# Layer one's normalised x made in phase one and kept in device memory in long rows

**Trace summary.** How to read it: one execution, slowest core, us unless ns; L and a number is a source line. 1 busy time by engine, 2 the same in 40 slices (tenths; PEclk the granted TensorE clock), 3 DMA queues, 4 the chain that set the end, 5 groups by cost and what they waited for, 6 DMA issues and landing times. The chain is left out here.

```text
span 1479.1 us, 34144 instructions
## 1 busy us (share of the span) xinstructions
PE 1077.6 (73%) x11785; PEld 855.3 (58%) x11787; DVE 1051.6 (71%) x3854; ACT 688.5 (47%) x1821; POOL 896.8 (61%) x905
## 2 busy tenths in 40 slices
PE   2109999999968958869745776676767576765967
PEld 1106656566648948859624555555556455645967
DVE  4799999999955645633436887878788787845342
ACT  5009999999925616316123443433434343422010
POOL 2118877777777777775047777777777777730000
PEclk9959999999976968959755887877677788856989
DMA  1502222222222400000023332333333243240001
GB/s 42 115 5 22 27 27 28 29 26 27 25 55 49 132 8 8 6 7 3 1 45 68 76 74 60 74 77 67 67 75 70 60 73 74 65 110 10 2 1 23
DMA packets 206007, 67.15 MB, mean 45 GB/s; under 512 B 183017, under 2 KB 188317, under 8 KB 205497
## 3 DMA queue, kind: packets, MB, share of 16 engines
q1 hardware_dynamic: 175449, 47.92, 15.5%
q0 software_dynamic: 27776, 16.30, 8.0%
q10 hardware_dynamic: 2614, 0.75, 0.2%
HBM read 55.15 MB, written 11.79 MB: 45 GB/s over the span
## 5 line engine op out<-in xcount | busy, mean ns | idle before, releaser
L697 POOL DMA_INDIRECT AT<-msgsrc,tail x425 | 416.9, 981 | 193.8 <-issue 128.3
L676 POOL DMA_INDIRECT records_by_cell<-tail x420 | 449.5, 1070 | 127.9 <-issue 127.9
L1107 PE MATMUL psum<-arena,AT 125*128 125x192 bf16 x3125 | 266.3, 250 | 30.4 <-ACTq L394 29.8
L1107 PEld LDWEIGHTS psum<-arena,AT 125*128 125x128 bf16 x3125 | 264.3, 100 | 32.5 <-ACTq L394 30.2
L1469 DVE TENSOR_SCALAR arena<-arena 128x500 bf16<-128x500 f16 x808 | 253.3, 352 | 0.2
L1025 PE MATMUL psum<-arena 128*125 128x500 bf16 x808 | 216.5, 390 | 8.1 <-DVE arena L1471 8.1
L750 ACT ACTIVATE arena<-tabs,arena 128x125 f16<-128x125 f16 x404 | 135.8, 384 | 37.2 <-DVEq L394 37.2
L1222 PE MATMUL psum<-tail,arena 108*128 108x256 bf16 x154 | 36.4, 327 | 137.2 <-issue 125.5
L1025 PEld LDWEIGHTS psum<-arena 128*125 128x125 bf16 x808 | 95.0, 137 | 43.3 <-DVE arena L1471 9.0
L764 ACT CAST AT<-psum 125x500 f32 x202 | 115.2, 570 | 5.2 <-PE psum L1025 3.5
L1471 DVE TENSOR_SCALAR arena<-tabs,arena 128x125 bf16<-128x125 f16 x404 | 115.5, 286 | 0.0
(11 more groups left out here) (325 smaller groups left out, 1865.5 us busy)
## 6 DMA issues: line engine op xcount, KB each, us to landing
AT<-rows_by_cell SPq DMA_DIRECT2D x77, 250.0 KB
AT<-msgsrc,tail POOLq DMA_INDIRECT x430
records_by_cell<-tail POOLq DMA_INDIRECT x420
tail<-in_edge_attr_dram SPq DMA_DIRECT2D x201, 32.0 KB
at_back<-AT SPq DMA_DIRECT2D x1, 3456.2 KB
AT<-at_back SPq DMA_DIRECT2D x1, 3456.2 KB
records_by_cell<-arena SPq DMA_DIRECT2D x1, 1600.0 KB, 6.6
arena<-records_by_cell SPq DMA_DIRECT2D x16, 100.0 KB
```

What stands on the lines that cost most here:

```text
L676: g.indirect_dma_start(recS, bass.IndirectOffsetOnAxis(idxs[:, n:n + 1], 0), recb[:, j % 2, 5 * i:5 * i + 5], None).then_inc(moved[j % 2], 16)
L697: g.indirect_dma_start(msg[:, u, i, :], None, msgsrc, bass.IndirectOffsetOnAxis(srcs[:, k % (BR * BATCH), i:i + 1], 0)).then_inc(gathered[ ...
L1107: last = mm(bank(j % G, 3 * D, Q), at3[:, b, j * P:j * P + Q], zs[:, b, :, :].rearrange("p k f -> p (k f)"), start=(b == 0), stop=(b == NB ...
```

**Starting point.**

| what | value |
|---|---|
| median of 3 runs | 1478.92 us (1478.71 to 1480.14) |
| profiled execution's own time | 1480.91 us |
| its span | 1479.1 us |
| busy: TensorE, VectorE, ScalarE, GpSimd | 1077.6, 1051.6, 688.5, 896.8 us |
| store of 1600 KB in phase one, from issue to landing | 6.6 us |
| granted TensorE clock, 426 to 437, 437 to 448, 448 to 476 us | 0.50, 0.50, 0.56 of full speed |

**Computes.**

```python
def _layernorm(x, axis=-1, eps=1e-05):
    m = jnp.mean(x, axis=axis, keepdims=True)
    v = jnp.var(x, axis=axis, keepdims=True)
    return (x - m) / jnp.sqrt(v + eps)
...
h = jnp.maximum(_layernorm(x, axis=-1), 0.0)
x = x + _L0_gnn_ref(h, src, dst, edge_attr_16, ...)   # three message passings: W0, W1, W2
h = jnp.maximum(_layernorm(x, axis=-1), 0.0)
x = x + _L1_gnn_ref(h, edge_attr_3, src, dst, ...)
h = jnp.maximum(_layernorm(x, axis=-1), 0.0)
x = x + _L2_gnn_ref(h, src, dst)
h = jnp.maximum(_layernorm(x, axis=-1), 0.0)
x = x + _L3_gnn_ref(h, src, dst)
```

**Change tried.** The load of x in phase three, the two halves' normalisation on VectorE and ScalarE behind it, and its waits go away. In phase one x is loaded into `raw` (a part of AT not yet in use). VectorE makes the row means, GpSimd subtracts them, ScalarE squares, VectorE sums the squares, ScalarE takes the root, VectorE the reciprocal, and GpSimd multiplies. SyncE stores the product in device memory as 125 rows of 6400 bytes and waits for it before it leaves phase one. In phase three SyncE loads two halves of these rows straight into H_, and VectorE only passes the arrival on to TensorE. The ReLU is the one that ScalarE already applies when it copies the transposed blocks.

```diff
@@ -298,6 +298,8 @@
         recs = early(10640, 5 * MOVES, Q).rearrange("p (x k) -> p x k", k=5)
         fold = early(6240, LI * 6 * HB, Q).bitcast(F16).rearrange("p (i x) -> p i x", i=LI)
         half_, t1_, v1_, third_ = (early(12740 + 420 * k, MOVES, Q) for k in range(4))
+        raw = early(0, BLK, P).rearrange("p (j f) -> p j f", j=NB)
+        raw_sq = early(6900, BLK, P).rearrange("p (j f) -> p j f", j=NB)
         cnt = early(35150 + 34, JA, GR)
         mm2 = early(35200 + 60, 4, GR)
         okm = early(35264, 4, GR)
@@ -323,6 +325,7 @@
         recD = nc.dram_tensor("records", (JA, Q, 5 * LI), F32).ap()
         recS = nc.dram_tensor("records_by_cell", (SLOT_ROWS + MOVES * Q, 5), F32).ap()
         recS_v = recS[0:SLOT_ROWS, :].rearrange("(p c) k -> p c k", c=CELLS)
+        hD = nc.dram_tensor("x_normed", (P, NB, D), F32).ap()
         rD = nc.dram_tensor("rows_by_cell", (CELLS * Q,), BF16).ap()
         atD = nc.dram_tensor("at_back", (P, (NB - BACK) * DP), BF16).ap()
         x_v = x.rearrange("(j q) f -> q j f", q=P)
@@ -335,6 +338,7 @@
         phase_left = sem("phase_left")
         idx_in, idx_pads, eaL_in, w_in, x_again, ea3w_in = (sem(n) for n in ("idx_in", "idx_pads", "eaL_in", "w_in", "x_again", "ea3w_in"))
         x_in = [sem(f"x_in{h}") for h in range(2)]
+        raw_in, raw_stats, normed_out = sem("raw_in"), sem("raw_stats"), sem("normed_out")
         dn2_in, dn2_ready, counted, counts_sum, starts_ready = (sem(n) for n in ("dn2_in", "dn2_ready", "counted", "counts_sum", "starts_ready"))
         span_ok, jm_ready, jm_T, fetched = (sem(n) for n in ("span_ok", "jm_ready", "jm_T", "fetched"))
         ohq_ready, before_ready, ahead_ready, ahead_step = (sem(n) for n in ("ohq_ready", "before_ready", "ahead_ready", "ahead_step"))
@@ -453,6 +457,9 @@
             for k, r in enumerate((g0, be0, g1, be1, mb1)):
                 sp.dma_start(rows[:, k, :], r.rearrange("(a f) -> a f", a=1).to_broadcast([P, D])).then_inc(w_in, 16)
 
+            for a, b in LANES:
+                sp.dma_start(raw[a:b], x_v[a:b]).then_inc(raw_in, 16)
+
             def last_of_ea():
                 sp.dma_start(eaL[0:RP, :, 0:EF], ea16[FS * SE:FS * SE + RP * CS, :].rearrange("(p i) f -> p i f", i=CS)).then_inc(eaL_in, 16)
                 sp.dma_start(eaL[RP:RP + 1, 0:REM - RP * CS, 0:EF], ea16[FS * SE + RP * CS:E, :].rearrange("(r e) f -> r e f", r=1)).then_inc(eaL_in, 16)
@@ -476,6 +483,10 @@
             sp.wait_ge(recs_ready, 2)
             sp.dma_start(recD.rearrange("j p x -> p j x"), recs.rearrange("p (j x) k -> p j (x k)", j=JA)).then_inc(recs_out, 16)
             sp.wait_ge(recs_out, 32)
+            sp.wait_ge(centred, 2)
+            for a, b in LANES:
+                sp.dma_start(hD[a:b], raw[a:b]).then_inc(normed_out, 16)
+            sp.wait_ge(normed_out, 16 * len(LANES))
             leave(sp, 1)
 
             for m in range(RING, NBAT):
@@ -505,7 +516,7 @@
             sp.wait_ge(eaL_in, sp.snap(landed, min_val=32, max_val=NW * (16 * NS + 32) + 32))
             for half, js in enumerate(HALVES):
                 for a, b in LANES:
-                    sp.dma_start(R_[a:b, js], x_v[a:b, js]).then_inc(x_in[half], 16)
+                    sp.dma_start(H_[a:b, js], hD[a:b, js]).then_inc(x_in[half], 16)
             sp.wait_ge(eaS_stored, 16)
             for n in range(3 * NT):
                 if n == 2:
@@ -655,11 +666,16 @@
             g.memset(grid[:, 0:1], float(DP - W))
             g.memset(steps_of[:, NS - 1:NS], 0).then_inc(pads_ready, 1)
 
+            pool.wait_ge(raw_stats, 1)
+            g.tensor_tensor(raw, raw, mean_n.unsqueeze(2).to_broadcast([P, NB, D]), ALU.subtract).then_inc(centred, 1)
             pool.wait_ge(ohq_ready, 1)
             g.tensor_scalar(third_, tab_j, -2.0, float(PER - 2 - SLOT_ROWS), ALU.mult, ALU.add).then_inc(ahead_ready, 1)
             g.tensor_tensor(t1_, q_f, q_f, ALU.add).then_inc(ahead_step, 1)
             pool.wait_ge(ahead_step, 1)
             g.tensor_tensor(t1_, t1_, tab_a, ALU.add).then_inc(ahead_ready, 1)
+            pool.wait_ge(raw_stats, 2)
+            pool.wait_ge(squared, 1)
+            g.tensor_tensor(raw, raw, tmp_n.unsqueeze(2).to_broadcast([P, NB, D]), ALU.mult).then_inc(centred, 1)
             leave(pool, 1)
 
             def block_in(j):
@@ -731,9 +747,13 @@
             a.copy(identw, ident[:, :])
             act.wait_ge(fetched, 48 * JA)
             a.copy(recs[:, :, 2:5], ea_w.rearrange("p (x k) -> p x k", k=3)).then_inc(recs_ready, 1)
+            act.wait_ge(centred, 1)
+            a.activation(raw_sq, raw, ACT.Square).then_inc(squared, 1)
             for h in range(2):
                 act.wait_ge(before_sum, h + 1)
                 a.copy(cum[:, h, 0, :], psum[:, 6, 32:32 + HQ]).then_inc(before_ready, 1)
+            act.wait_ge(var_ready, 1)
+            a.activation(tmp_n, var_n, ACT.Sqrt).then_inc(std_ready, 1)
             leave(act, 1)
             base_at = [ctx.enter_context(act.register(f"base_act{i}")) for i in range(2 * BASES)]
 
@@ -792,14 +812,14 @@
                 act.wait_ge(turned, n + 1)
                 a.activation(hT[:, n % 2, 0:nj * P], bank(n % 2, nj * P, D), ACT.Relu).then_inc(hT_ready, 1)
 
-            roots = [0]
+            roots = [1]
 
             def root():
                 act.wait_ge(var_ready, roots[0] + 1)
                 roots[0] += 1
                 return roots[0]
 
-            normed, halves = [0], [0]
+            normed, halves = [2], [0]
 
             def node_root():
 
@@ -823,7 +843,6 @@
                             last.then_inc(rounded, 1)
                 last.then_inc(zs_ready, 1)
 
-            node_root()
             for l in range(3):
                 for g in range(NT + 1):
                     n = NT * l + g
@@ -1402,6 +1421,10 @@
             link(v.tensor_copy(Wall[0:D, :, 1, :], psum[0:D, 7, 0:3 * D].rearrange("p (l f) -> p l f", l=3)))
             link(v.tensor_copy(Wall[:, :, 2, :], both))
 
+            dve.wait_ge(raw_in, 16 * len(LANES))
+            link(v.tensor_reduce(mean_n, raw, X, ALU.add))
+            v.tensor_scalar(mean_n, mean_n, 1.0 / D, None, ALU.mult).then_inc(raw_stats, 1)
+
             dve.wait_ge(fetched, 48 * JA)
             a1 = chain.start(v.tensor_copy(sf, src_w))
             a2 = chain.start(v.tensor_copy(df, dst_w))
@@ -1426,7 +1449,13 @@
                 v.tensor_tensor(ohq[:, h].rearrange("p i (q j) -> p i q j", j=HB),
                                 tab_q.rearrange("p (q j) -> p q j", j=HB).unsqueeze(1).to_broadcast([Q, LI, NB, HB]),
                                 qm[:, h].unsqueeze(2).to_broadcast([Q, LI, NB, HB]), ALU.is_equal).then_inc(ohq_ready, 1)
+            dve.wait_ge(squared, 1)
+            link(v.tensor_reduce(var_n, raw_sq, X, ALU.add))
+            v.tensor_scalar(var_n, var_n, 1.0 / D, EPS, ALU.mult, ALU.add).then_inc(var_ready, 1)
             for h in range(2):
+                if h:
+                    dve.wait_ge(std_ready, 1)
+                    v.reciprocal(tmp_n, tmp_n).then_inc(raw_stats, 1)
                 dve.wait_ge(before_ready, h + 1)
                 for i in range(LI - 1):
                     link(v.tensor_tensor(cum[:, h, i + 1, :], cum[:, h, i, :], ohq[:, h, i, :], ALU.add))
@@ -1532,13 +1561,11 @@
                 roots[0] += 1
                 dve.wait_ge(std_ready, roots[0])
 
-            normed, split_ = [0], [0]
-
-            def layernorm(x_, outer=None, arrives=None):
+            normed, split_ = [1], [0]
+
+            def layernorm(x_, outer=None):
 
                 for k, js in enumerate(HALVES):
-                    if arrives is not None:
-                        dve.wait_ge(arrives[k], 16 * len(LANES))
                     last = chain.start(v.tensor_reduce(mean_n[:, js], x_[:, js, :], X, ALU.add))
                 chain.after(last)
                 link(v.tensor_scalar(mean_n, mean_n, 1.0 / D, None, ALU.mult))
@@ -1660,8 +1687,9 @@
                 v.tensor_tensor(H_[:, js, :], H_[:, js, :], scale_f.unsqueeze(1).to_broadcast([P, nj, D]), ALU.add).then_inc(h_ready, 1)
 
 
-            layernorm(R_, arrives=x_in)
-            turns_of_halves()
+            for half, js in enumerate(HALVES):
+                dve.wait_ge(x_in[half], 16 * len(LANES))
+                dve.sem_inc(h_ready, js.stop // 4 - js.start // 4 + (js.stop == NB))
             dve.wait_ge(indeg_ready, 1)
             link(v.tensor_copy(indeg1, psum[0:P, 7, 0:NB]))
             for l in range(3):
```

**Forecast.** It took TensorE, waiting for x's normalisation, to bound the start of phase three: 1478.9 - 11.1 (gap) + 0.8 (phase one) + 1.5 (allowance), about 1470 us, 8 times in 10 between 1466.5 and 1476.5.

**Outcome.** The edit hardly moved the run time (-0.18%).

The changed kernel took 1476.25 us (median of 20 runs, 1472.9 to 1478.59), the kernel before 1478.85 us (20 runs, 1475.65 to 1482.14). The ratio is 0.9982, 95% interval 0.9974 to 0.9990, which is 2.7 us less (1.5 to 3.8 us). The profiled execution took 1476.74 us and its span is 1475.0 us.

The account below looks back on a forecast made before the run.

Parts of the forecast that it names:

- TensorE's idle 11.12 us is on the path, and the normalisation ends it: Start of phase three: TensorE, which leads there, idles 11.12 us after the in-degree products until x is normalised; 11.1 us goes.
- The cause of the late x is its load in pieces of 256 bytes: Phase three's load of x: four issues of 256-byte pieces take 11.26 us, so VectorE gets its first half at 438.65 us.
- The long rows land by about 432 us: Phase three: 800 KB of normalised rows, asked for at about 426 us, land before the in-degree products end; 1600 KB took 6.6 us.
- With x there, nothing else holds the first product: Start of layer one: not stated; the forecast starts transposes near 436.5 us and counts the whole 11.1 us gap as gone.
- Phase one grows by 0.8 us, with 1.5 us allowed beside it: Phase one: sums mostly fit VectorE's waits, reciprocal added, GpSimd passes of about 3.4 us off the path; 1.5 us for mishaps.
- The strongest way to a slower end: GpSimd is held by VectorE and its store ends late: Phase one: GpSimd passes take 12 us each beside VectorE's f16 passes, 14 us lost, about 1482 us; slower given 0.07.
- Little of the lead is taken back later: Phase three: TensorE leads and GpSimd's scatter ends with tens of microseconds to spare, so little of the 11.1 us is lost.

**Why the prediction was wrong.**

The prediction was 1470 us, between 1466.5 and 1476.5, a gain of 8.9 us; the kernel took 1476.25 us, a gain of 2.7 us. The direction was right. That the time lies inside the range, by 0.25 us, is owed to the width of the range and not to the sum. The ratio of 0.9982 is a change within 0.2%, which the prediction had given a chance of 0.08.

The main cause of the miss is the store of the edge-attribute sums, one DMA of 17 rows of 12.5 KB whose packets go out one after another, for about 10 us, right where the change acts. The prediction did not count it. The stage from the start of the in-degree products to layer one's first weight product fell from 23.49 to 16.11 us, 7.4 us where 11.1 were forecast, and then hung on that store. With the store cut into 16 rows and 1 row, and nothing else altered, the changed kernel's stage was 12.37 us, the whole 11.1 us under before, and the kernel took 1471.76 us, 9.2 us (7.1 to 11.3) under the kernel before on the same chip. The second cause is phase one: the change's part in phase one alone cost 4.0 us (2.5 to 5.5), where 2.3 us had been allowed, and the part in phase three alone gave 6.1 us (4.1 to 8.1).

This does not make the change worth 9.2 us. The same cut of the store in the kernel before, without the change, brought its stage to 17.74 us and its time down by 6.1 us (4.0 to 8.0): about half of TensorE's idle 11.1 us had been the store's doing. On top of the cut store the change shortens the stage by 5.4 us and the kernel by about 3 us (1471.76 against 1474.60 us on the same chip, five runs each, so a rough figure), not clearly more than the 2.7 us that it gave without the cut.

Step by step:

- **TensorE's idle 11.12 us is on the path, and the normalisation ends it.** Right. All of it was there to be had: with the change and the cut store the stage was 12.37 us against 23.49 us before, 11.1 us less.
- **The cause of the late x is its load in pieces of 256 bytes.** This step failed. In the kernel before, with the same small pieces and only the store cut, the four issues took 4.14 us instead of 11.26 us and the first half arrived at 431.14 us instead of 438.65 us. In the trace of the kernel before, SyncE's queue moved 6 packets from 429 to 433 us, while the store held 6.0% of 16 engines' time, about one engine. The records of single packets show the load's share of that engine going one packet of 256 bytes after each packet of the store, of 0.47 us or more. So the long issue that was read as the price of the load's shape was time in which SyncE could not go on.
- **The long rows land by about 432 us.** Failed for the same reason. They were waited for until about 439.6 us, after the in-degree products had ended at 438.48 us. From 434 to 438 us the load moved 6 packets, and the store 6. The estimate took its rate from a store of phase one that had nearly all the time of the 16 engines from 47 to 51 us. By itself this delay cost nothing: in the run without GpSimd's multiplication the rows were in time for the transposes, and the stage was still 15.90 us.
- **With x there, nothing else holds the first product.** Not said, but the sum counts the whole gap, and this failed too. The sums of the edge attributes have to come back from device memory before that product. Before, they were asked for at 437.36 us and were in time for a product at 449.30 us; with the change they were asked for at 439.42 us, and the product waited 2.37 us for them. Counted from the start of the in-degree products, this second arm is 16.1 us long and x's arm, with the change, 13.7 us; so the gain ended where the second arm stands.
- **Phase one grows by 0.8 us, with 1.5 us allowed beside it.** Too small: 3.7 us. The two reductions fitted as forecast (1.82 and 1.81 us). The mis-sized term is GpSimd's pass, taken to be off the path. Each pass took 2.87 us. VectorE's running sum of f16 pairs beside the second took 11.82 us instead of 9.22 us, and 9.15 us without that pass; a cast beside the first took 1.07 us instead of 0.38 us, for which no run took the pass away. Together that is 3.3 of the 3.7 us.
- **The strongest way to a slower end: GpSimd is held by VectorE and its store ends late.** The contention was real but fell on the other engine: GpSimd's passes took 2.87 us, SyncE asked for the store at 85.16 us, and VectorE paid. The pass of 3.10 us for 420 elements that this was worked out from was a wait and not a rate, as far as the rows show: in the kernel before it ended 0.4 us after VectorE's long instruction (62.81 against 62.42 us), and in the changed kernel again 0.4 us after it (63.60 against 63.19 us).
- **Little of the lead is taken back later.** Not contradicted. From the first weight product to the span's end the kernel before took 1029.8 us and the changed one 1031.1 us. In the seven profiles it is 1028.8 to 1032.1 us, though none of the edits was aimed at that part, so a single profile says nothing finer.

Two things stay open. The profiled pair is 5.4 us apart at the first product, and the medians 2.7 us. Phase one's loss had shrunk to 2.0 us at the in-degree products in the profile of the change and was 3.3 us there in the profile of its phase-one part alone, in part because VectorE's last wait in phase two, behind a load, varied from execution to execution (1.95 and 2.83 us, and 2.81 us before); with that and the spread of 3.3 us behind the first product the two agree, but no run separates them. And the cut store took 6.5 us (4.1 to 8.9) off the changed kernel's time, where its stage accounts for 3.7 us.

Two pages bear on this. The Trainium skill's page "DMA: Bandwidth & Descriptors", in the section "Why a DMA increments its semaphore by 16 and not by 1", says that a DMA issued by SyncE or ScalarE uses the largest number of engines, up to 16, that divides the slowest dimension of both its sides; by that rule 17 rows go to 1 engine and 16 rows to 16, and the traces agree (6.0% against 87.4% of 16 engines' time). The Trainium skill's page "SBUF — State Buffer", in the section "SBUF: two separate sides", says that VectorE, in a two-port mode or with two inputs in SBUF, and GpSimd hold one pair of ports in turn, each for a whole instruction; the trace agrees, in that 34 short VectorE instructions lost 2.6 us beside one GpSimd pass of 2.87 us.

**What to carry to other kernels.**

Before shortening the arm that ends a wait last, time every other arm that the next instruction needs, here the round trip of the edge sums, since the gain ends where the second one stands. When a DMA's issue or landing is slow, look at what the DMA engines do in that stretch before blaming the transfer's shape: here a queue at one sixteenth of the engines' time, with the others nearly idle, was a transfer that went out packet after packet, and cutting it into 16 rows and a remainder was worth 6.1 us without any other change, more than the change itself. Work given to GpSimd beside VectorE's two-input passes was not free for VectorE (2.6 us for a pass of 2.87 us): price it as if it stood on VectorE's own path.

**What the runs showed of the hardware that was not expected.**

A store on ScalarE's queue lengthened the issue of another engine's DMAs: SyncE's four issues of the load of x took 11.26 us beside it and 4.14 us once the store was spread. While the store's packets of 12.5 KB went out one after another, the load's packets went between them one for one, whether they had 256 bytes or 3.3 KB. A GpSimd tensor pass over 1600 f32 elements took 2.87 us both where VectorE was mostly idle (beside one cast) and beside its f16 sums; in the second place it cost VectorE 2.6 us, nearly its whole length.
